# Moving the decoding of the chosen experts to VectorE in 16 bits, and the softmax sums of all heads to GpSimd

## The diff under test

In the feed-forward half `codes` and `coded` become 16-bit floats; the code of an expert is shifted by 2048, so that it is exact in them, and the block numbers that it is compared with are shifted by 16. The order of chosen experts becomes (k, h) instead of (h, k), so that heads lie innermost. VectorE now multiplies `match` by `codes`, folds 20 to 10 and 10 to 5, and reduces the 5, each between two weighings. GpSimd only forms the codes. In attention GpSimd adds all four heads; VectorE adds none. Normalising waits for the other chunk's previous normalising as well.

```diff
-    def add_up(eng, unit_engine, sem_done, b, g, u, h0, h1_):
...
     for u in range(len(UNITS)):
-        add_up(pool, nc.gpsimd, pool_sums, b, g, u, 0, POOL_HEADS)
+        add_up(b, g, u)
...
-        if u >= 1:
-            add_up(dve, nc.vector, dve_sums, b, g, u - 1, POOL_HEADS, HG)
...
+            dve.wait_ge(mixed_free[1 - c], n + 1 + c)
...
-    codes = sb("codes", [P, FH, CANDS], F32)
+    codes = sb("codes", [P, CANDS, FH], F16)
-    place = sb("place", [P, FH, TOPK], U16)
+    place = sb("place", [P, TOPK, FH], U16)
-    coded = sb("coded", [P, CANDS, CHOSEN], F32)
+    coded = sb("coded", [P, CANDS, CHOSEN], F16)
...
-            nc.gpsimd.tensor_tensor(coded[:].rearrange("p c (h k) -> p c h k", h=FH),
-                                    match[:].rearrange("p c (h k) -> p c h k", h=FH), per_cand, ALU.mult)\
-              .then_inc(matching, 1)
-            pool.wait_ge(matching, MATCH * j + 1)
-            nc.gpsimd.tensor_tensor(coded[:, 0:CANDS // 2, :], coded[:, 0:CANDS // 2, :], coded[:, CANDS // 2:CANDS, :],
-                                    ALU.add).then_inc(matching, 1)
...
             if step == 0:
+                nc.vector.tensor_tensor(coded[:].rearrange("p c (k h) -> p c k h", h=FH),
+                                        match[:].rearrange("p c (k h) -> p c k h", h=FH),
+                                        codes[:, :, None, :].broadcast_to([P, CANDS, TOPK, FH]), ALU.mult)\
+                  .then_inc(summing, 1)
             if step == 1:
-                nc.vector.tensor_reduce(expert[:], coded[:, 0:CANDS // 2, :].rearrange("p c x -> p x c"), AX_X, ALU.add)\
-                  .then_inc(deciding, 1)
...
+                nc.vector.tensor_tensor(coded[:, 0:10, :], coded[:, 0:10, :], coded[:, 10:20, :], ALU.add)\
+                  .then_inc(summing, 1)
...
+                nc.vector.tensor_tensor(coded[:, 0:5, :], coded[:, 0:5, :], coded[:, 5:10, :], ALU.add)\
+                  .then_inc(summing, 1)
             if step == 3:
+                nc.vector.tensor_reduce(expert[:], coded[:, 0:5, :].rearrange("p c x -> p x c"), AX_X, ALU.add)\
+                  .then_inc(deciding, 1)
```

More of the change, by code:

```diff
@@ L33 @@
 QT = SEQ // P
-POOL_HEADS = 3
 CHUNK = 512
@@ L175, in attention @@
     pool_sums = sem("pool_sums")
-    dve_sums = sem("dve_sums")
     mixed_free = [sem(f"mixed_free{c}") for c in range(2)]
@@ L465, in total @@
             pe.wait_ge(pool_sums, RING + 12 * n + (4, 12)[c])
-            pe.wait_ge(dve_sums, RING + 12 * n + (4, 12)[c])
             for h in range(HG):
@@ L579, in body @@
                     act.wait_ge(pool_sums, 12 * n + u + 1)
-                    act.wait_ge(dve_sums, 12 * n + u + 1)
                     for h in range(HG):
@@ L599, in _, with add_up @@
     def _(pool):
+        def add_up(b, g, u):
+            c, kt = UNITS[u]
+            q0, w = unit_span(c, kt)
+            n = GROUPS * b + g
+            at = q0 - CHUNK * c
+            src = probs[u % RING][:, :, 0:w]
+            dst = sums[c][:, :, at:CHUNK]
+            if kt == 0:
+                return
+            pool.wait_ge(exponentials, 2 + 48 * n + HG * (u + 1))
+            if kt == 1:
+                pool.wait_ge(mixed_free[c], n + 1)
+                before = probs[(u - 1) % RING][:, :, :]
+                if at:
+                    pool.sem_inc(passed, 1)
+                    nc.gpsimd.tensor_scalar(sums[c][:, :, 0:at], before[:, :, 0:at], 1.0, None, ALU.mult)
+                nc.gpsimd.tensor_tensor(dst, before[:, :, at:CHUNK], src, ALU.add).then_inc(pool_sums, 2)
+            else:
+                pool.wait_ge(pool_sums, RING + 12 * n + u)
+                nc.gpsimd.tensor_tensor(dst, dst, src, ALU.add).then_inc(pool_sums, 1)
         def body(b, last):
@@ L613, in _ @@
         dve.sem_inc(exponentials, 2)
-        for start_free in (mixes, pool_sums, dve_sums):
+        for start_free in (mixes, pool_sums):
             dve.sem_inc(start_free, RING)
@@ L751, in body @@
                         normalise(b, g, 0, last)
-                add_up(dve, nc.vector, dve_sums, b, g, len(UNITS) - 1, POOL_HEADS, HG)
             if last:
@@ L828, in feed_forward @@
     numbers = sb("numbers", [P, P, NEAR], F16)
+    block_numbers = sb("block_numbers", [P, BLOCKS, NEAR], F16)
     eps = sb("eps_ffn", [P, 1], F32)
@@ L882, in feed_forward @@
     matched = sem("matched")
-    matching = sem("matching")
+    summing = sem("summing")
     exponed = sem("exponed")
@@ L899, in feed_forward @@
     stored = [sem(f"stored{i}") for i in range(2)]
-    DECIDE, MATCH = 7, 2
+    DECIDE, FOLD = 7, 3
     def looped(eng, body):
@@ L948, in _ @@
         pe.wait_ge(key_copied, 1)
-        pe.wait_ge(ffn_setup, 6)
+        pe.wait_ge(ffn_setup, 7)
         pe.wait_ge(bias_loaded, 16 * BIAS_PARTS)
@@ L1109, in decode @@
             pool.sem_inc(passed, 1)
-            nc.gpsimd.tensor_scalar(ranksf[:, :, 0, :], ranksf[:, :, 0, :], float(KEYS), None, ALU.mult)\
-              .then_inc(coding, 1)
+            nc.gpsimd.tensor_scalar(ranksf[:, :, 0, :], ranksf[:, :, 0, :], float(KEYS), float(EXPERTS // 2), ALU.mult,
+                                    ALU.subtract).then_inc(coding, 1)
             pool.wait_ge(coding, 3 * j + 2)
-            ops = candidates(ranksf[:, :, 0, :], ranksf[:, :, 1, :], codes)
+            pool.wait_ge(summing, FOLD * j)
+            ops = candidates(ranksf[:, :, 0, :], ranksf[:, :, 1, :], codes[:].rearrange("p c h -> p h c"))
             for a, b, o in ops:
@@ L1120, in decode @@
                                     ALU.subtract).then_inc(lowered, 1)
[L1121 to L1124, removed]
-            nc.gpsimd.tensor_tensor(coded[:].rearrange("p c (h k) -> p c h k", h=FH),
-                                    match[:].rearrange("p c (h k) -> p c h k", h=FH), per_cand, ALU.mult)\
-              .then_inc(matching, 1)
-            pool.wait_ge(matching, MATCH * j + 1)
-            nc.gpsimd.tensor_tensor(coded[:, 0:CANDS // 2, :], coded[:, 0:CANDS // 2, :], coded[:, CANDS // 2:CANDS, :],
-                                    ALU.add).then_inc(matching, 1)
         copy_x(0, 0, False)
         copy_x(1, 1, False)
-        pool.wait_ge(ffn_setup, 6)
+        pool.wait_ge(ffn_setup, 7)
         decode(0)
@@ L1160, in _ @@
         nc.vector.tensor_copy(numbers[:], iota[:, :, None].broadcast_to([P, P, NEAR])).then_inc(ffn_setup, 1)
+        nc.vector.tensor_scalar(block_numbers[:], iota[:, 0:BLOCKS, None].broadcast_to([P, BLOCKS, NEAR]),
+                                float(BLOCKS // 2), None, ALU.subtract).then_inc(ffn_setup, 1)
         nc.vector.tensor_copy(cand_no[:], iota[:, 0:CANDS, None].broadcast_to([P, CANDS, CHOSEN])).then_inc(ffn_setup, 1)
@@ L1174, in _ @@
         nc.vector.memset(sided[:], 0.0).then_inc(ffn_setup, 1)
-        dve.wait_ge(ffn_setup, 6)
+        dve.wait_ge(ffn_setup, 7)
         def search(j):
             dve.wait_ge(keys_ready, j + 1)
-            dve.wait_ge(matching, MATCH * j)
+            dve.wait_ge(coding, 3 * j)
             dve.sem_inc(passed, 1)
@@ L1200, in search @@
             for h in range(FH):
-                last = nc.vector.max_index(place[:, h, :], best[:, h, :], cand[:, h, :])
+                last = nc.vector.max_index(place[:, :, h], best[:, h, :], cand[:, h, :])
             last.then_inc(picked, 1)
             dve.wait_ge(picked, 2 * (j + 1))
-            flat = place[:].rearrange("p h k -> p (h k)")
+            flat = place[:].rearrange("p k h -> p (k h)")
+            dve.wait_ge(summing, FOLD * j)
             nc.vector.tensor_tensor(match[:], flat[:, None, :].broadcast_to([P, CANDS, CHOSEN]), cand_no[:],
@@ L1213, in decide @@
                 nc.vector.tensor_reduce(denom[:], expo[:], AX_X, ALU.add).then_inc(deciding, 1)
+                dve.wait_ge(coding, 3 * (j + 1))
+                dve.wait_ge(matched, j + 1)
+                nc.vector.tensor_tensor(coded[:].rearrange("p c (k h) -> p c k h", h=FH),
+                                        match[:].rearrange("p c (k h) -> p c k h", h=FH),
+                                        codes[:, :, None, :].broadcast_to([P, CANDS, TOPK, FH]), ALU.mult)\
+                  .then_inc(summing, 1)
@@ L1214, in decide @@
             if step == 1:
-                dve.wait_ge(matching, MATCH * (j + 1))
-                nc.vector.tensor_reduce(expert[:], coded[:, 0:CANDS // 2, :].rearrange("p c x -> p x c"), AX_X, ALU.add)\
-                  .then_inc(deciding, 1)
-            if step == 2:
                 dve.wait_ge(deciding, n + 1)
                 nc.vector.reciprocal(denom[:], denom[:]).then_inc(deciding, 1)
-            if step == 3:
+                dve.wait_ge(summing, FOLD * j + 1)
+                nc.vector.tensor_tensor(coded[:, 0:10, :], coded[:, 0:10, :], coded[:, 10:20, :], ALU.add)\
+                  .then_inc(summing, 1)
@@ L1222, in decide @@
+            if step == 2:
                 dve.wait_ge(deciding, n + 2)
                 dve.wait_ge(choices_turned, j)
```

(16 more changed lines are left out.)

## The program it belongs to

```python
s1t, i1 = lax.top_k(s1, TOP_K)            # 8 of 64, for each of 8 heads
s2t, i2 = lax.top_k(s2, TOP_K)
all_scores = (s1t[..., :, None] + s2t[..., None, :]).reshape(-1, N_HEADS, TOP_K * TOP_K)
all_idx = (i1[..., :, None] * N_KEYS + i2[..., None, :]).reshape(-1, N_HEADS, TOP_K * TOP_K)
scores, best = lax.top_k(all_scores, TOP_K)
indices = jnp.take_along_axis(all_idx, best, axis=-1)
inner = jnp.einsum('bd,bhkd->bhk', x, w_down[indices])
vals = jax.nn.relu(inner) * jax.nn.softmax(scores, axis=-1)
out = jnp.einsum('bhk,bhkd->bd', vals, w_up[indices])
```

## Baseline

| quantity | value |
|---|---|
| median of 3 runs | 4060.83 us (4047.49 to 4068.28) |
| profiled execution's own time | 4044.74 us |
| its span | 4042.6 us |
| VectorE busy | 3407.7 us, 84% |
| TensorE busy (matmul) | 3166.2 us, 78% |
| GpSimd busy | 1586.5 us, 39% |
| ScalarE busy | 1429.5 us, 35% |
| `expert` reduction, VectorE, 640 elements a partition | 1.30 us |
| `match` comparison, VectorE, 1280 elements | 0.83 us |
| `sided` product, VectorE, 4096 elements, shortest and longest of 128 | 2.28 and 4.59 us |

### One profiled run, no edit

The page is one execution under the profiler, slowest core; times in us unless marked ns, Lnnn a source line. Parts: engine busy times, 40 slices in busy tenths (PEclk is TensorE's granted clock), DMA queues, the critical chain, the costliest instruction groups (busy, mean ns, idle before and its releaser), DMA issues.

```text
span 4042.6 us, 79879 instructions
## 1 busy us (share of the span) xinstructions
PE 3166.2 (78%) x28168; PEld 2092.2 (52%) x28168; DVE 3407.7 (84%) x8031; ACT 1429.5 (35%) x2690; POOL 1586.5 (39%) x996
## 2 busy tenths in 40 slices
PE   6778787787888878788667777777877787777777
PEld 3333343343333333343356676667766776677667
DVE  3777767777776877777689999999999999999998
ACT  0444444444444444444222223222333233222322
POOL 0544434444443443444343334333433344333431
PEclk7989999998999989999788888889888888889888
DMA  2111011011011101101100000000000000000000
GB/s 53 32 34 28 24 33 35 24 27 34 19 33 33 29 23 34 34 17 33 51 3 3 2 2 2 2 3 2 2 2 3 2 2 2 3 2 2 2 3 4
DMA packets 60384, 68.06 MB, mean 17 GB/s; under 512 B 23089, under 2 KB 33230, under 8 KB 59998
## 3 DMA queue, kind: packets, MB, share of 16 engines
q1 hardware_dynamic: 60190, 65.56, 6.4%
HBM read 10.45 MB, written 4.19 MB: 4 GB/s over the span
## 4 chain that ended last, share of the span: by engine, by line
DVE 31%; issue 13%; PE 6%; DVEq 1%; ACT 0%; DMA 0%; SPq 0%; ACTq 0%
DVE sided L1262 6%; DVE ranks L1188 5%; DVE row_hot L1269 4%; DVE tops L1183 3%; DVE vals L1277 3%; PE weight_ps L993 2%; PE key_ps L961 2%; DVE place L1201 2%; DVE block_hot L1250 2%; DVE match L1205 1%; DVE best L1196 1%; DVE expert L1216 1%; DVE cand L1191 1%; PE key_ps L962 0%; PE inner_ps L980 0%
## 5 line engine op out<-in xcount | busy, mean ns | idle before, releaser
L583 ACT ACTIVATE probs<-score 128x512 f32<-128x512 f32 (+3 forms) x1536 | 707.8, 489 | 814.0 <-PE score L441 436.5
L667 DVE TENSOR_REDUCE maxima<-wide 128x1 f32<-128x768 f32 (+6 forms) x704 | 686.9, 1023 | 206.3 <-PE wide L414 202.5
L258 POOL TENSOR_TENSOR sums<-sums,probs 128x1536 f32<-128x1536 f32 (+3 forms) x256 | 606.4, 2369 | 397.9 <-ACT probs L583 394.3
L993 PE MATMUL weight_ps<-sided,row_hot 128*128 128x64 f16 x8192 | 359.6, 206 | 427.3 <-DVE row_hot L1269 378.4
L438 PE MATMUL score<-stack 98*128 98x512 f16 (+3 forms) x1536 | 510.9, 350 | 115.5 <-ACT probs L583 105.5
L412 PE MATMUL wide<-stack 96*128 96x512 f16 (+3 forms) x1536 | 440.5, 363 | 190.5 <-DVE maxima L667 99.2
L993 PEld LDWEIGHTS weight_ps<-sided,row_hot 128*128 128x128 f16 x8192 | 321.0, 106 | 502.3 <-issue 241.2
L1063 ACT ACTIVATE vals<-inner_ps 128x512 f32<-128x512 f32 x512 | 305.6, 597 | 660.3 <-PE inner_ps L980 660.3
L1262 DVE TENSOR_TENSOR sided<-block_hot,weight 64x4096 f16<-64x4096 f16 x128 | 514.1, 4017 | 4.5
L1107 POOL CAST ranksf<-ranks 128x128 f32<-128x128 uint32 x64 | 23.5, 367 | 1175.3 <-DVE ranks L1188 1175.3
L980 PE MATMUL inner_ps<-xT,down 128*128 128x128 f32 x4096 | 480.9, 278 | 2.2 <-ACT vals L1063 2.2
(11 more groups left out here) (120 smaller groups left out, 4482.1 us busy)
## 6 DMA issues: line engine op xcount, KB each, us to landing
stack<-parts SPq DMA_DIRECT2D x768, 64.0 KB, 2.0
out_dram<-result SPq DMA_DIRECT2D x64, 64.0 KB, 1.5
down<-in_downT_dram SPq DMA_DIRECT2D x1, 2048.0 KB, 9.0
stack<-neg_parts SPq DMA_DIRECT2D x64, 8.0 KB, 1.8
x_next<-in_xT_dram SPq DMA_DIRECT2D x8, 116.0 KB
x_here<-in_xT_dram SPq DMA_DIRECT2D x8, 116.0 KB
peT<-in_peT_dram SPq DMA_DIRECT2D x1, 512.0 KB, 4.6
peb<-in_pe_dram SPq DMA_DIRECT2D x1, 512.0 KB, 5.7
```

The lines of the kernel that those rows point to most:

```text
L258: unit_engine.tensor_tensor(dst, dst, src, ALU.add).then_inc(sem_done, 1)
L583: nc.scalar.activation(probs[u % RING][:, h, 0:w], score[h % 2][:, 0:w], ACT.Exp)\
L667: nc.vector.tensor_reduce(maxima[:, heads[0]:heads[0] + n, qt], src, AX_X, ALU.max)\
L993: mm = nc.tensor.matmul(weight_ps[:, k % 2, 2 * BLOCKS * s:2 * BLOCKS * (s + 1)], row_hot[:, t // NEAR, :, t % NEAR], sided[:, FAR * part ...
```

## Forecast, written ahead of the run

VectorE was taken to bound the feed-forward half, and was busy 25.4 of 26.0 us in attention's wide-maxima stretch. From 4061 us, 170 (feed-forward) and 80 (attention) came off: 3811 us, range 3735 to 3890 us.

## Timing with the edit

Run time went down by 7.6%.

The changed kernel took 3750.59 us (3743.79 to 3759.38, 4 runs) against 4058.61 us before in the same comparison: a ratio of 0.9243, 95% interval 0.9212 to 0.9274. That is 308 us less, 7.6%.

What follows compares the result with a forecast made beforehand.

Steps and rivals of the forecast that it cites:

- Feed-forward: Feed-forward tile: `sided` pair gives back 3.5 us, decoding costs 0.8 us; net 2.7 us, about 170 us over 63 tiles.
- The signs: Feed-forward half before: `sided` pair took 8.12 us, equally large row_hot 2.29 us; GpSimd's fold of only 640 elements 3.46 us.
- One reading: Feed-forward half before: VectorE's and GpSimd's instructions each end about 2.1 us after the other's, as if held back.
- The terms of the decoding: VectorE, feed-forward tile: product, folds and strided reduction cost 2.1 us, less the 1.30 us reduction removed: 0.8 us.
- Attention: Attention: without VectorE's adds, which wait on GpSimd, TensorE gets buffers earlier; 2.5 us from each of 32 head groups, 80 us.
- GpSimd's longer adds: Attention: GpSimd's full add grows from 3.44 to about 4.6 us, but four buffers absorb five such adds.
- The way to a slower kernel: Whole kernel: `sided` keeps 8.1 us, decoding adds 50 to 90 us, GpSimd's adds 1 us a group; about 4160 us.

## Afterwards

### Why the prediction was right, and where it was off

**The main cause.** VectorE and GpSimd kept each other waiting whenever GpSimd read SBUF and VectorE ran an instruction with two inputs in SBUF, and the change takes nearly all of these meetings away. Of the 308 us that the kernel got faster, the traces put 175 us in the feed-forward half and 125 us in attention and set-up; it took 3751 us where I had forecast 3811. In the feed-forward half this shows directly: with GpSimd's old product and fold run again into a buffer that nobody reads, the kernel went from 3751 to 3961 us, and the two products that build `sided` from 4.6 back to 7.9 us. In attention, VectorE's share of the adding put back as reductions of one SBUF operand cost nothing that shows (3750.7 us); the same work put back as adds of two SBUF operands took 4145.3 us. One meeting is new, and small: the product of `y` and `moments`, eight times in the kernel, went from 1.23 us to 1.61 us in the median.

**How they wait.** The two do not share; one stands still for the other. A two-input add of VectorE that started 0.09 us after a GpSimd add of 4.50 us took 4.97 us where it takes 0.68 us alone, and a reduction of as many elements took 0.68 us beside GpSimd's adds. The Trainium skill, page "SBUF — State Buffer", section "Who interferes with whom", says that a VectorE instruction with two SBUF inputs contends with a GpSimd instruction that reads SBUF, and that one with at most one SBUF input, outside the two-port modes, does not; its section "SBUF: two separate sides" calls the shared pair of ports "an exclusive lock, not a bandwidth split". The traces agree with both. Where each engine has work in a row they go by turns: GpSimd's product, the first `sided`, GpSimd's fold, the second `sided`, GpSimd's copy, each recorded from before its turn.

**Feed-forward, right.** I had said that the two `sided` products were held up by GpSimd and would fall from 8.12 to 4.6 us, that decoding on VectorE would add 0.8 us, and that a tile would take 28.3 us, 170 us less in all. Measured were 4.61 us, 0.7 to 0.8 us, 28.38 us and 175 us. The signs lay in the page before already: `row_hot` of the same 4096 elements took 2.29 us, the shortest `sided` 2.28 us, and GpSimd's fold of half as many elements took as long as its product. An engine's recorded duration holds the time for which it was locked out. One reading was loose: I had each engine's instruction end about 2.1 us after the other's. The `sided` products do end about 2.1 us after GpSimd's instructions, but GpSimd's fold ends 1.4 us after the first `sided`: the lag is the work of the one that waited, and the fold has less of it.

**The terms of the decoding.** The product of `match` and `codes` that VectorE took over was priced by the comparison of 1280 elements at 0.83 us and took 0.82; the folds of 640 and 320 elements took 0.44 and 0.32 us where I had 0.40 and 0.25; the reduction over 320 elements 0.72 where I had 0.65.

**Attention, right in its mechanism, too small in size.** I had said that VectorE's adds wait on GpSimd and keep TensorE from its buffers, and expected 2.5 us from each of 32 groups of heads, 80 us; it was 125 us, 3.9 us a group. (The 0.68 us that I gave for an add where GpSimd is idle stands in the trace before, but not in the rows that I named for it.) The 2.5 us were an expectation without a sum behind it, a little more than half of the 4.6 us between the 26.0 us of the stretch in which VectorE takes a group's row maxima and TensorE's 21.4 us of work there. That stretch alone gave 26 - 23 = 3 us. VectorE spent 2.4 + 5.0 = 7.4 us on its five adds there before; TensorE's own 21.3 us nearly fill the 23 us now, and that ends the gain. Over all 32 groups TensorE's waits for the maxima and their buffers fell from 141.3 to 47.6 us, which is 94 of the 125 us. The rest I put down to adds and copies outside of that stretch, such as the copy of 128 elements that took 1.47 us in the mean before and 0.22 us at its shortest; no run shows that part by itself.

**GpSimd's longer adds, nearly right.** I had said that adds of 4.6 us over all four heads would be absorbed by the four buffers of exponentials, and had put their cost at nothing. They took 4.53 us, and with one head left out of them the kernel took 3734.9 us: they cost 16 us, or 0.5 us a group.

**The way to a slower kernel, wrong.** It had `sided` slow by its own access pattern. Each of its 128 instructions now takes between 2.28 and 2.29 us with the pattern unchanged. It also had GpSimd's longer adds cost 1 us a group, twice what was measured.

### What to carry to other kernels

Look for an instruction on VectorE that takes different times for the same shape, or longer than a like one of the same size, and see whether a GpSimd instruction runs under it: what is recorded as busy time may be waiting. Work handed to GpSimd to relieve VectorE is paid for by every VectorE instruction with two SBUF inputs that meets it, so place such work where VectorE reads PSUM or reduces one operand, keep VectorE's two-input work away from it, or take it back to VectorE where a cheap 16-bit form exists (here 0.7 us of work in place of 3.5 us of waiting). Splitting one sum between the two engines was the worst of the choices tried here: both come up at nearly the same moment, when the data are ready.

### What the runs showed that was not expected

A third of a GpSimd add more made the shared sum far worse: with VectorE's adds at their old places, adds of 3.44 us on GpSimd gave 4061 us and adds of 4.53 us gave 4145 us, even though the second kernel has the faster feed-forward half. Its attention and set-up end at 2348.0 us instead of 2050.4 us. That is 3.34 us instead of 1.42 us for a VectorE add of 512 elements. Length need not be all of it: GpSimd's adds over four heads also wait for the fourth head's exponentials, as VectorE's do, and the two then start closer together (0.09 us apart in the case shown, 1.26 us in one before, at 1024.45 and 1025.71 us). No run separates the two.

Beside the two-input adds, a copy with one SBUF input was held up as well. In the run with the old adds back, all copies of 128 elements, with ns as min/median/max:

```profile
L707 DVE TENSOR_SCALAR spare<-probs x32: 211/3403/3434, 103.7 to 2226.6; 128x128 f32<-128x128 f32 x32
```

Alone it takes 0.21 us; half of them took 3.4 us or more, the length of the GpSimd add of 1536 elements that runs there:

```profile
1004.96 3.44 POOL L595 TENSOR_TENSOR sums<-probs 128x1536 f32<-128x1536 f32 x1
1005.09 3.40 DVE L707 TENSOR_SCALAR spare<-probs 128x128 f32<-128x128 f32 x1
```

The copy ended at 1008.49 us, 0.09 us after that add. The Trainium skill, page "SBUF — State Buffer", section "Who interferes with whom", counts `tensor_scalar` among the operations that can enter a two-port mode and so contend; the trace agrees.

A two-input product with one input in PSUM was never held up, although it writes SBUF: in the changed kernel the product that normalises (`mixed` in PSUM by `recip`) ran at times under a GpSimd add and kept its duration in all 64 instances.

```profile
L686 DVE TENSOR_TENSOR catT<-mixed,recip x64: 690/691/693, 149.0 to 1846.3; 128x512 f32<-128x512 f32 x64
```

One of them started at 913.70 us, inside GpSimd adds that ran from 903.59 to 915.41 us. So for such products it is the second SBUF input that matters, not the writing of 512 elements, by which the adds put back differ from the reductions too.
